# Moving per-node sums of edge outputs from one-hot matmuls to a segmented scan, a row table in HBM and indirect DMA

**Profile.** One profiled execution on the slowest core, in us unless ns is written; L12 is line 12 of the kernel. 1 busy time (PEld: TensorE's weight loads), 2 busy tenths in 40 slices (PEclk: granted clock), 3 DMA queues, 4 the chain that ended last, 5 costly groups with the idle time before them and its releaser, 6 DMA issues.

```text
span 447.4 us, 5894 instructions
## 1 busy us (share of the span) xinstructions
PE 414.6 (93%) x2045; PEld 345.5 (77%) x2045; DVE 294.5 (66%) x837; ACT 146.6 (33%) x343; POOL 67.5 (15%) x72
## 2 busy tenths in 40 slices
PE   2999999999999889999999899999998999997757
PEld 2788867899778777888888778887887798894456
DVE  5879575875944974576458745754487357788783
ACT  2452323232323344423043444230334333413320
POOL 4000000004105101051051010510510005022000
PEclk9999999999999999999999999999999999998856
DMA  7800000000023000000250000002600000000202
GB/s 226 296 2 0 1 1 0 1 0 2 0 85 104 1 1 1 1 0 1 86 196 0 0 0 0 0 1 70 212 0 0 1 0 2 1 1 0 94 1 94
DMA packets 14055, 16.62 MB, mean 37 GB/s; under 512 B 1616, under 2 KB 9168, under 8 KB 14032
## 3 DMA queue, kind: packets, MB, share of 16 engines
q1 hardware_dynamic: 12288, 13.05, 8.7%
q0 software_dynamic: 1024, 3.15, 2.2%
q10 hardware_dynamic: 720, 0.13, 0.2%
HBM read 8.99 MB, written 7.34 MB: 36 GB/s over the span
## 4 chain that ended last, share of the span: by engine, by line
PE 73%; DVE 20%; issue 2%; ACT 2%; POOL 1%; DMA 1%; ACTq 0%; DVEq 0%; POOLq 0%
PE bank L408 20%; PE bank L409 20%; PE bank L410 20%; DVE rows L1082 4%; PE bank L634 2%; DVE B L1079 2%; DVE stats L1193 1%; DVE X L1079 1%; PE bank L546 1%; DVE lr L1082 1%; DMA lr<-in_d 1%; DVE B2l L1079 1%; PE bank L647 1%; DVE lnw L1079 1%; PE bank L703 1%
## 5 line engine op out<-in xcount | busy, mean ns | idle before, releaser
L1079 DVE TENSOR_TENSOR X<-bank,X 128x128 f32<-128x128 f32 (+4 forms) x104 | 41.5, 401 | 61.8 <-ACT B2h L798 41.6
L408 PE MATMUL bank<-Zh,Vh 128*128 128x384 f32 x192 | 66.8, 348 | 3.5 <-DVE B2l L1079 3.4
L409 PE MATMUL bank<-Zl,Vh 128*128 128x384 f32 x192 | 65.0, 338 | 0.0
L410 PE MATMUL bank<-Zh,Vl 128*128 128x384 f32 x192 | 64.9, 338 | 0.0
L408 PE MATMUL bank<-MT_hi,x0h 128*128 128x512 f32 x128 | 52.3, 408 | 0.0
L409 PE MATMUL bank<-MT_lo,x0h 128*128 128x512 f32 x128 | 50.6, 396 | 0.0
L410 PE MATMUL bank<-MT_hi,x0l 128*128 128x512 f32 x128 | 50.5, 394 | 0.0
L814 ACT ACTIVATE Vh<-bank 128x512 fp32r<-128x512 f32 x48 | 27.9, 595 | 58.9 <-PE bank L410 46.4
L408 PEld LDWEIGHTS bank<-Zh,Vh 128*128 128x128 f32 x192 | 36.0, 188 | 8.4 <-DVE B2l L1079 6.6
L798 ACT ACTIVATE B<-bank 128x128 f32<-128x128 f32 x64 | 17.6, 275 | 66.0 <-PE bank L410 66.0
L1079 DVE TENSOR_TENSOR Vl<-bank,Vh 128x512 fp32r<-128x512 f32 x32 | 21.7, 686 | 25.4 <-ACT Vh L814 25.4
(11 more groups left out here) (287 smaller groups left out, 841.5 us busy)
## 6 DMA issues: line engine op xcount, KB each, us to landing
X<-in_x SPq DMA_DIRECT2D x4, 1024.0 KB, 8.9
x_rows<-X SPq DMA_DIRECT2D x12, 256.0 KB, 2.4
out<-X SPq DMA_DIRECT2D x3, 1024.0 KB, 4.6
A<-in_adj SPq DMA_DIRECT2D x2, 512.0 KB, 4.8
out<-X SPq DMA_DIRECT2D x1, 512.0 KB, 2.8
out<-X SPq DMA_DIRECT2D x2, 256.0 KB, 2.2
rows<-x_rows,gidx POOLq DMA_INDIRECT x12, 4.1
irow<-in_src SPq DMA_DIRECT2D x1, 128.0 KB, 10.4
```

Source lines behind the costliest of these rows:

```text
L408: pe.matmul(o, ah, bh, start=start, stop=False)
L409: pe.matmul(o, ah, bl, start=False, stop=False)
L410: return pe.matmul(o, al, bh, start=False, stop=stop)
L1079: return dve.tensor_tensor(o, x_, y_, op)
```

**Timings so far.**

| what | value |
|---|---|
| time, median of 3 runs | 450.18 us (449.89 to 450.65) |
| profiled execution, its own time | 449.26 us |
| its span | 447.4 us, mean granted TensorE clock 0.973 |
| busy PE / PEld | 414.6 us (93%) / 345.5 us (77%) |
| busy DVE / ACT / POOL | 294.5 (66%) / 146.6 (33%) / 67.5 us (15%) |
| store of x1 tiles, 256 KB each, issue to landing | 2.4 us median |
| store of half an output group, 512 KB, issue to landing | 2.8 us |
| indirect gather of edge rows, issue to landing | 4.1 us median |
| multiply-add or subtract of 128x512 on VectorE, in the timeline | 0.69 us |
| copy of a 128x512 bank by ScalarE, in the timeline | 0.63 us |

**Task.**

```python
h = relu(layernorm(x))
# layer 1: 8 Euler steps; linear in the node matrix, computed by the kernel as powers and a cube
for _ in range(8):
    f = alph * 0.5 * (adj @ h - h) + h @ w_eff - h + x0
    h = h + f / 8
x = x + h
# layer 2: attention over edges (src, dst)
h = relu(layernorm(x))
Xq, Xv = h @ W_lin.T, h @ W_val.T
e = sum(leaky_relu(Xq[:, src] + Xq[:, dst]) * a) + log(adj[src, dst] + 1e-8)
attn = softmax of e over the edges that share a src
Y = segment_sum(attn * Xv[:, dst], src, 512)
x = x + Y @ W_out.T
```

**Patch.** For layer 2 of groups 0 and 1 (eight batches) the one-hot `scatter` and `second_layer` are gone. VectorE runs a segmented running sum over the weighted values along the sorted edges (`weigh_sum`), so that the last edge of each src holds the whole sum of its node; `project_out` multiplies all edges as before; ScalarE copies the two result banks out (`sums_out`), one store of 512 KB writes them as rows 1 to 256 of a table in HBM (row 0 is zero), GpSimd fetches for each node the row of its last edge (row 0 if it has none) with four indirect DMAs and adds them to X with four additions. The incoming rows share memory with `B2h`, and the first `blocks` of the next group wait for the additions. Groups 2 and 3 keep the one-hot matmuls.

For all groups the high and low halves of the attention are stacked on the partitions of one tile, and `spread` takes one matmul per batch instead of two. The first two powers of the next group's first batch move between cube stages one and two, `project_out` moves behind the first tile of cube stage two, and `gather` of batches 0 and 1 moves behind the first two `blocks` of batch 1. VectorE and ScalarE orders follow. The setup has two clears of tiles, one more comparison, the zero row's store, and the index of each node's last edge (`setup_last_edges`).

```diff
@@ SyncE
+            sp.wait_ge(S.tb_step, 3)
+            sp.dma_start(y_rows[0:1, :], urow[8:9, :]).then_inc(S.y_stored, 16)
...
                         sp.wait_ge(S.a2_out, g * NT + t + 1)
                         sp.dma_start(x1_rows...[t], X[:, g, :, t, :]).then_inc(S.x1_stored, 16)
+                        if g and t == 0:
+                            sp.wait_ge(S.y_added, g)
+                            sp.wait_ge(S.y_out, g * ET)
+                            sp.dma_start(y_rows[1:E + 1, :].rearrange("(t p) w -> p t w", p=P), yf[:, :, :]).then_inc(S.y_stored, 16)
@@ GpSimd
+            def gather_sums(g):
+                pool.wait_ge(S.a1_mm, (g + 2) * NT)
+                pool.wait_ge(S.y_stored, (g + 2) * 16)
+                for t in range(NT):
+                    pool.indirect_dma_start(
+                        yin[:, t, :], None, y_rows,
+                        bass.IndirectOffsetOnAxis(ap=yidx[:, t:t + 1], axis=0)).then_inc(y_in[t], 16)
+            def add_sums(g):
+                for t in range(NT):
+                    pool.wait_ge(y_in[t], (g + 1) * 16)
+                    mm = pool.tensor_tensor(xg(g, None, t), xg(g, None, t), yin[:, t, :].rearrange(...), ALU.add)
+                mm.then_inc(S.y_added, 1)
             def body(g, last):
                 gather_rows(g)
...
                 if not last:
                     x0_norm(g + 1, 1)
+                    gather_sums(g - 1)
+                    add_sums(g - 1)
@@ TensorE, spread
-                    for i, m in enumerate(end_softmax(p)[3:] if last else (atth[:, :], attl[:, :])):
-                        mm = pe.matmul(spread_bank(p, last)[...], selr[:, b, :], m, start=(i == 0), stop=(i == 1))
+                    mm = pe.matmul(spread_bank(p, last)[...], selr[:, b, :],
+                                   end_softmax(p)[3] if last else att[:, :], start=True, stop=True)
@@ TensorE, body
-                powers(g, 0)
+                powers(g, 0, 2, 3)
                 powers(g, 1)
                 blocks(g, 0)
                 powers(g, 2)
+                blocks(g, 1, 0, 2)
                 gather(l, 0)
                 gather(l, 1)
-                blocks(g, 1)
+                blocks(g, 1, 2, NT)
...
                 cube(g, 3, 1)
-                project_out(l, 0)
-                project_out(l, 1)
                 if last:
+                    project_out(l, 0)
+                    project_out(l, 1)
                     end_cube(0)
                     end_cube(1)
-                for t in range(NT):
-                    if not last:
+                    for t in range(NT):
+                        scatter(t)
+                else:
+                    powers(g + 1, 0, 0, 2)
+                    cube(g, 0, 2)
+                    project_out(l, 0)
+                    project_out(l, 1)
+                    for t in range(1, NT):
                         cube(g, t, 2)
-                        if t:
-                            scatter(l, t - 1, False)
-                for t in range(0 if last else NT - 1, NT):
-                    scatter(l, t, last)
@@ ScalarE, blocks of batch 0
                             act.wait_ge(S.a1_mm, g * NT)
+                            act.wait_ge(S.y_added, g)
@@ VectorE
+            def weigh_sum(g, p):
+                dve.wait_ge(S.av_m, g * 2 + (p + 1))
+                for b in range(2):
+                    mm = scan(vv[:, 2 * p + b, :], same[:, 0:E], vv[:, 2 * p + b, :], 0.0, ALU.mult, ALU.add)
+                mm.then_inc(S.av_f, 1)
...
-                ts(selr[:, :, :], sel, 0.0, None, ALU.is_equal).then_inc(S.vv_free, 1)
+                dve.memset(att[:, :].bitcast(F32), 0.0)
+                dve.memset(selr[:, :, :].bitcast(F32), 0.0).then_inc(S.sel_clear, 1)
+                dve.wait_ge(S.sel_clear, 1)
+                ts(selr[Q:Q + GH, :, :], sel, 0.0, None, ALU.is_equal)
+                ts(selr[0:GH, :, :], sel, 0.0, None, ALU.is_equal).then_inc(S.vv_free, 1)
```

More of the change, by code:

```diff
@@ L133, in gnn_two_layers @@
             nrow = sb("nrow", [P, 2, E], F32, middle_scope)
+        with ExitStack() as sums:
+            yin = sb("yin", [P, NT, W], F32, sums)
         B2h = sb("B2h", [P, NT, W], F32R)
@@ L141, in gnn_two_layers @@
         Cl = sb("Cl", [P, NT, W], F32R)
+        with ExitStack() as leaving:
+            yf = sb("yf", [P, ET, W], F32, leaving)
         Gh = sb("Gh", [P, 2, 2 * E], F32R)
@@ L187, in gnn_two_layers @@
             [sem(f"end_{n}{h}") for h in range(2)] for n in "ln var std soft shift exp full".split()]
+        y_in = [sem(f"y_in{t}") for t in range(NT)]
         rows_in = [sem(f"rows_in{i}") for i in range(2 * ET)]
@@ L235, in end_softmax, with power_bank @@
             if h == 0:
-                return sm[0][:, :], sm[1][:, :], sm[2][:, :], atth[:, :], attl[:, :]
+                return sm[0][:, :], sm[1][:, :], sm[2][:, :], att[:, :]
             return (B1[0:GH, 0, 0:E], B1[0:GH, 0, E:2 * E], B1[0:GH, 1, 0:E],
-                    Ch[0:GH, 1, 0:E], Cl[0:GH, 1, 0:E])
+                    Ch[0:Q + GH, 1, 0:E])
+        def power_bank(g, b, j):
+            if b == 0 and j == 2 and not (type(g) is int and g == 0):
+                return PZ[0]
+            return VB[j]
         def gather_bank(b, last):
@@ L533, in powers @@
                     i = g * (GB * POW) + (b * POW + j)
-                    o = VB[j]
+                    o = power_bank(g, b, j)
                     if not (type(g) is int and g == 0 and b == 0):
                         pe.wait_ge(S.v_lo, i - 2)
-                        if b == 0 and j == 2:
+                        if b == 1 and j == 2 and not (type(g) is int and g == 0):
                             pe.wait_ge(S.a2_out, g * NT)
@@ L551, in powers, with blocks @@
                     mm.then_inc(S.v_mm, 1)
-            def blocks(g, b):
-                for t in range(NT):
+            def blocks(g, b, t0=0, t1=NT):
+                for t in range(t0, t1):
                     i = g * (GB * NT) + (b * NT + t)
@@ L645, in spread @@
                 for b in range(2 * p, 2 * p + 2):
-                    for i, m in enumerate(end_softmax(p)[3:] if last else (atth[:, :], attl[:, :])):
-                        mm = pe.matmul(spread_bank(p, last)[:, (b % 2) * E:(b % 2 + 1) * E], selr[:, b, :], m,
-                                       start=(i == 0), stop=(i == 1))
+                    mm = pe.matmul(spread_bank(p, last)[:, (b % 2) * E:(b % 2 + 1) * E], selr[:, b, :],
+                                   end_softmax(p)[3] if last else att[:, :], start=True, stop=True)
                 mm.then_inc(S.bc_mm, 1)
@@ L664, in project_out, with scatter @@
                 mm.then_inc(S.y_mm, 1)
-            def scatter(g, t, spare):
-                if t >= 2 and not spare:
-                    pe.wait_ge(S.s_out, g * NT + (t - 1))
+            def scatter(t):
                 if t == 1:
-                    pe.wait_ge(S.y_lo, g * ET + 2)
+                    pe.wait_ge(S.y_lo, ET)
                 for r in range(ET):
                     if t == 0:
-                        pe.wait_ge(S.y_lo, g * ET + (r + 1))
-                    o = scatter_bank(t, spare)[:, :]
+                        pe.wait_ge(S.y_lo, r + 1)
+                    o = scatter_bank(t)[:, :]
                     pe.matmul(o, scat[:, r, part(t)], Gh[:, r, :], start=(r == 0), stop=False)
@@ L727, in first_body @@
                 blocks(0, 3)
[L728 to L732, removed]
+                for t in range(NT):
+                    cube(0, t, 1)
+                powers(1, 0, 0, 2)
+                for t in range(NT):
+                    cube(0, t, 2)
+                    if t == 1:
+                        setup_logs()
             def body(g, last):
                 l = g - 1
-                powers(g, 0)
+                powers(g, 0, 2, 3)
                 powers(g, 1)
@@ L848, in gather @@
                     act.wait_ge(S.q_mm, g * 2 + 1)
+                if b == 0 and not last:
+                    act.wait_ge(S.y_stored, (g + 1) * 16)
                 copy(gathered(b // 2, last)[0][:, b % 2, :], gather_bank(b, last)).then_inc(S.g_hi, 1)
@@ L863, in attention_round, with sums_out @@
                 act.wait_ge(S.att_full, g + 1)
-                copy(atth[:, :], sm[1][:, :]).then_inc(S.att_hi, 1)
+                copy(atth, sm[1][:, :]).then_inc(S.att_hi, 1)
             def weigh(g, p, last=False):
                 act.wait_ge(S.av_f, g * 2 + (p + 1))
-                copy(weighted(p, last)[0],
-                     vv[:, 2 * p:2 * p + 2, :].rearrange("p b e -> p (b e)")).then_inc(S.av_hi, 1)
+                copy(weighted(p, last)[0], valued(p)).then_inc(S.av_hi, 1)
+            def sums_out(g, t):
+                if t == 0:
+                    act.wait_ge(S.y_mm, g * 2 + 2)
+                copy(yf[:, t, :], PL[t][:, :]).then_inc(S.y_out, 1)
             def edge_out(g, t):
@@ L890, in end_attention @@
             def end_attention(h):
-                _, full, _, hi_, _ = end_softmax(h)
```

(111 more changed lines are left out.)

69 lines of the change are left out of this document (39 added, 30 removed).

**Outcome.** Slower: a run takes 2.1% more time than it did.

The kernel with the change takes 457.87 us (median of 4 runs, 457.59 to 458.46). The kernel before takes 450.03 us beside it. The ratio is 1.0208, 95% interval 1.0166 to 1.0251: the change makes the kernel 2.1% slower, where 446 us was forecast. Single runs of the kernel before spread from 445.14 to 450.65 us there; the distance is larger than that. The profiled execution took 457.86 us, its span is 454.9 us, and the mean granted TensorE clock is 0.955 (before 447.4 us and 0.973).

What follows compares the result with a forecast made beforehand. TensorE was taken to bound the kernel where the change acts. From 450.2 us, 9.8 less on TensorE, plus 1 of setup and 5 of new waiting, gave about 446 us, range 441 to 451.

Steps and rivals of the forecast that it cites:

- What TensorE loses: On TensorE: 32 one-hot matmuls gone (7.4 us), 16 matmuls of spread (1.9 us), short waits (0.5 us), together about 9.8 us less.
- The chain of the sums: On GpSimd from project_out's end: copies, store, four gathers, last addition, some 15 us before the next edge rows may be fetched.
- The wait that this makes: VectorE stands at statistics of unlanded rows, holding low halves: 2 to 3 us in groups 2 and 3, 1 in group 1.
- The moved powers: Between the cube's end and the transposes: two powers (5.6 us) no longer there, only 2.9 us of blocks put there.
- The setup: Added on the path in the setup: about 1 us of VectorE work.
- The strongest way to end slower: Gathers of sums and rows collide, taking twice as long; two bodies each stand 6 us or more, giving about 453 us.

**Why the prediction was wrong.**

The main cause of the measured 457.87 us (450.03 before) is the order of GpSimd's list, which delivers late at a place that the moved powers had left without slack. In the kernel after, GpSimd fetches and adds the sums, then issues the edge-row gathers, then normalises the features of batch 2, and VectorE, in its own order, stands at these features (10.48 us once) and so is late with a low half (`B2l`) that TensorE needs. TensorE stands 4.2, 7.9 and 7.2 us in the bodies of groups 1 to 3, 19.3 us, where it stood 7.5 us before. Shown by two runs: with the features normalised earlier in GpSimd's list and nothing else changed the kernel took 446.05 us, and with the sums left out of GpSimd's list as well (and so missing from the output) it took 432.74 us.

Point by point:

- **What TensorE loses: right, if a little small.** The forecast was 9.8 us: 32 one-hot matmuls 0.23 us apart, 16 matmuls of spread, some short waits. From the end of the blocks of group 1 to that of group 2 there are 20 matmuls fewer (16 of 0.23 us and 4 of 0.12 us, 4.2 us by the forecast's prices). With GpSimd's sums out and the features early TensorE is busy 82.89 us there, before 87.84, so 4.9 us less; the 0.8 us above the forecast's price is explained by no row read here. That kernel is 16.7 us under the kernel before (449.41 less 432.74), more than 9.8, mainly because 6.5 us of the 7.5 us of old waits have gone too. The saving was there to be had, and the waits took it.
- **The chain of the sums: right, about 1 us short.** It was put at 15 us from the end of project_out to the last addition, with the edge rows free to start at 12 us without it. For the rows of group 2 the last matmul of project_out started at 214.27 us and the first gather at 230.55, 16.3 us; for those of group 3 it is 306.67 and 322.42 us, 15.8 us. With the sums left out the rows started at 12.2 us, so the sums make them 4.1 and 3.6 us late, not 3.
- **The wait that this makes: the step that failed.** It said "I expect 2 to 3 us of new waiting in the bodies of groups 2 and 3 and 1 us in group 1, about 5 us in all". The runs showed 0.8, 5.8 and 5.2 us more, 11.8 in all. The forecast followed one user of GpSimd, the edge rows, and not the instruction behind them, the normalising of the features of batch 2. When only these two operations were moved up, the waits shrank by 3.8, 3.1 and 3.0 us. With them early, the late rows alone were worth 4.3 and 4.1 us in the bodies with sums (4.7 falls to 0.4, 4.3 to 0.2 when the sums go), not 2 to 3.
- **The moved powers: mis-sized, and judged at the wrong place.** Two powers that no longer stand between the cube's end and the transposes of the edge rows were taken as 5.6 us, against 2.9 us of blocks put in their place. One of the two is only four transposes, so it is 3.2 us; and it counts earlier, at the wait for the features and the rows' statistics, where nothing had been put in return (the later gather comes after that place). There it added up in full with the sums: with the powers put back alone (449.41 us) the waits of groups 2 and 3 fell by 3.5 and 3.2 us, with the sums left out alone (449.07 us) by 4.0 and 3.3 us, together 7.5 and 6.5 us, and the waits at this place had grown by 7.4 and 6.8.
- **The clock: left out of the sum.** After the wait of 7.9 us the matmuls of 384 columns start 0.32 us apart until 246.3 us, where 0.18 us is usual. From the end of the blocks of group 1 to that of group 2 TensorE is busy 84.50 us in the kernel after, at a mean granted clock of 0.96, and 82.89 us at 1.00, with as many matmuls, where sums and late features are gone: 1.6 us. The same comparison gives 1.5 us for the stretch before it and 1.7 us for the one behind it, 4.9 us in all.
- **The end stage: not looked at.** It is 2.2 us longer. ScalarE copies the second half of the weighted values behind the last tile of the cube, also in the last body, where no powers follow that could hide it. TensorE stands 1.4 us at project_out, and from 395 to 400 us its granted clock is 0.50. With that copy put back alone the kernel took 451.75 us; the profiled end was 3.1 us shorter, and the other part of the 5.7 us by which the median fell (457.47 less 451.75) is unexplained.
- **The setup: priced at 1 us, measured 0.3.** The first bias addition on GpSimd, behind the setup and the first group's blocks, starts at 109.08 us, before at 108.78.
- **The strongest way to end slower** named the right engine: bodies that stand 6 us or more behind colliding gathers, for 453 us. Its size for groups 2 and 3 was met (7.9 and 7.2 us; the time of 453 us was passed, with the clock and the end stage on top), though not by a collision that doubles the gathers: the gathers of sums took 5.3 us to land in the median, edge rows 4.2 us (before 4.1). It was order.

A row that could have told: in the kernel before, VectorE already waited for ScalarE's copy of these features (its timeline has 1.38 us at 322.76 us, and the view of waits has 12.8 us in 6 waits on `x0h`), and GpSimd's timeline has the normalisation directly behind the four gathers:

```profile
228.68 0.95 POOL L381 DMA_INDIRECT rows<-x_rows,gidx  x1 [0.30 <-issue]
229.65 1.05 POOL L356 TENSOR_TENSOR xt<-X,mean 128x512 f32<-128x512 f32 x1
...
322.76 0.69 DVE L1085 SCALAR_TENSOR_TENSOR x0l<-xt,x0h 128x512 fp32r<-128x512 f32 x1 [1.38 <-ACT x0h L806]
```

Whatever delays the gathers delays the features by the same time: they start 4.8 us after the first gather before (224.89 to 229.65 us) and 4.7 us after it in the kernel after (230.55 to 235.28 us).

**What to carry to other kernels.**

When work goes to an engine that looks idle (GpSimd was 15% busy), follow not only the new chain but the next instructions in that engine's list: each inherits the wait of the new ones, and the price depends on which of them another engine needs first. Put what another engine needs first ahead of waits on DMA; here two operations moved up turned 457.9 us into 446.1 us. And when other work is moved ahead of a wait in the same change, subtract its time from the slack at that wait, not at a later one.

**What the runs showed of the hardware that was not expected.**

The granted clock follows a wait with a delay and adds to its price. The windows of the kernel after around the wait of 7.9 us, TensorE alone (window, its length, busy time and matmuls, granted clock, DMA share, GB/s):

```profile
240.00:242.00 2.00, 0.00 (x0) 0.50 0.00 0
242.00:244.00 2.00, 1.10 (x3) 0.50 0.00 0
244.00:246.00 2.00, 2.00 (x8) 0.50 0.00 0
246.00:248.00 2.00, 2.00 (x13) 0.89 0.00 0
248.00:250.00 2.00, 2.00 (x12) 1.00 0.02 4
```

TensorE stands from 235.0 to 242.9 us. The clock is still at its upper level, 2.4 GHz, when the wait begins (the granted clock from 235 to 240 us is 0.96 on the mean); from 240 us on it is at its lower level, 1.2 GHz, for the rest of the wait and the first 3 us after it, and by 248 us it is back. The Trainium skill, page "TensorE: Matmul & The Clock Gate", section "HAM oscillation — how this bites in real kernels", says that a wait between batches of matmuls can bring the clock down, so that each batch starts cold; the trace agrees, with 0.32 us between matmuls of 384 columns just after the wait and 0.18 us later.

The same wait does not cost the same: with 4.20 us of waiting in the body of group 1 in both kernels and the same work, the time from the end of the blocks of group 0 to that of group 1 is 85.9 us in the kernel after and 86.9 us with the sums left out. The granted clock in the 5 us behind the wait (150 to 155 us) was 0.66 in the one and 0.50 in the other.
